# Sorted experts behind attention: high parts of the up weights by way of DRAM, three tile tables, 39 tiles

**Profile.** The page is one execution under the profiler, slowest core; times in us unless marked ns, Lnnn a source line. Parts: engine busy times, 40 slices in busy tenths (PEclk is TensorE's granted clock), DMA queues, the critical chain, the costliest instruction groups (busy, mean ns, idle before and its releaser), DMA issues.

```text
span 457.2 us, 14652 instructions
## 1 busy us (share of the span) xinstructions
PE 401.4 (88%) x6026; PEld 332.2 (73%) x6026; DVE 286.6 (63%) x784; ACT 244.2 (53%) x511; POOL 245.3 (54%) x278
## 2 busy tenths in 40 slices
PE   8989999899999999999999999996866775398990
PEld 4667788788887887888788888876755665187870
DVE  3486677487667647865865786688983646134540
ACT  5556556566664566666555666653642352034440
POOL 4342335546736573764558376363674565246772
PEclk9999999999999999999999999998986998579996
DMA  8900100011011000100200010010121132323420
GB/s 269 309 16 24 50 3 24 27 36 61 2 47 49 27 24 26 55 19 27 69 26 24 4 49 2 26 48 2 40 58 48 37 105 86 114 81 100 117 68 0
DMA packets 22530, 25.18 MB, mean 55 GB/s; under 512 B 2707, under 2 KB 17685, under 8 KB 22464
## 3 DMA queue, kind: packets, MB, share of 16 engines
q1 hardware_dynamic: 19072, 17.47, 12.9%
q0 software_dynamic: 2864, 6.50, 4.0%
q10 hardware_dynamic: 528, 0.26, 0.2%
HBM read 16.67 MB, written 8.08 MB: 54 GB/s over the span
## 4 chain that ended last, share of the span: by engine, by line
PE 72%; DVE 11%; ACT 5%; issue 4%; DMA 3%; SPq 2%; POOL 1%; POOLq 0%; DVEq 0%
PE bank L603 19%; PE bank L666 11%; PE bank L611 10%; PE bank L655 7%; PE bank L621 6%; PE bank L844 6%; PE bank L634 6%; PE bank L825 3%; PE bank L682 1%; PE bank L833 1%; ACT turned L962 1%; DMA qk<-sorted_rows 1%; DVE top L1139 1%; DVE soft L1140 1%; DVE x_lo L1158 1%
## 5 line engine op out<-in xcount | busy, mean ns | idle before, releaser
L488 POOL TENSOR_TENSOR soft<-soft,inv 128x1024 f32<-128x1024 f32 x32 | 61.7, 1930 | 93.1 <-DVE inv L1146 93.1
L949 ACT COPY qk<-bank 128x512 f32<-128x512 f32 x104 | 60.5, 584 | 32.8 <-PE bank L603 30.3
L666 PEld LDWEIGHTS bank<-wo_sb,attended 128*128 128x128 f32 x512 | 68.2, 198 | 10.6 <-DVE values L1154 4.3
L666 PE MATMUL bank<-wo_sb,attended 128*128 128x128 f32 x512 | 69.7, 283 | 5.0 <-DVE values L1154 4.1
L611 PE MATMUL bank<-rounded 128*128 128x512 f32 x192 | 62.8, 427 | 6.5 <-ACT dot L972 1.6
L967 ACT COPY attended<-bank 128x512 f32<-128x512 f32 x64 | 34.4, 589 | 60.0 <-PE bank L655 60.0
L1139 DVE TENSOR_REDUCE top<-bank 128x8 f32<-128x512 f32 x64 | 43.8, 684 | 32.6 <-PE bank L621 32.5
L603 PE MATMUL bank<-rounded,parts 128*128 128x512 f32 x192 | 58.1, 416 | 1.5 <-ACT qk L949 1.2
L603 PE MATMUL bank<-x_hi,parts 128*128 128x512 f32 x128 | 53.2, 425 | 0.2 <-ACT qk L949 0.2
L1145 DVE TENSOR_REDUCE total<-soft 128x16 f32<-128x1024 f32 x32 | 38.9, 1215 | 16.9 <-ACT soft L958 16.9
L611 PEld LDWEIGHTS bank<-rounded 128*128 128x128 f32 x192 | 31.3, 189 | 20.8 <-issue 7.4
(11 more groups left out here) (165 smaller groups left out, 717.1 us busy)
## 6 DMA issues: line engine op xcount, KB each, us to landing
qk<-sorted_rows SPq DMA_DIRECT2D x40, 130.0 KB, 2.1
ctxT<-ctx_t SPq DMA_DIRECT2D x8, 256.0 KB, 2.7
upw<-up_w SPq DMA_DIRECT2D x1, 2048.0 KB, 12.5
xin<-x SPq DMA_DIRECT2D x7, 256.0 KB, 2.9
xres<-x SPq DMA_DIRECT2D x7, 256.0 KB, 2.8
sorted_rows<-pad_row SPq DMA_DIRECT2D x8, 130.0 KB, 1.9
out<-qk,numbers POOLq DMA_INDIRECT x40, 2.3
values<-wk SPq DMA_DIRECT2D x2, 256.0 KB, 4.6
```

Source lines behind the costliest of these rows:

```text
L488: nc.gpsimd.tensor_tensor(rows_of, rows_of, inv[:, b2].unsqueeze(2).to_broadcast([P, HEADS, SEQ]), ALU.mult).then_inc(normed, 1)
L666: last = mm(Y_BANK[:, 0:D], attended[:, b2, j, :], wo_sb[:, j, :], start=(j == 0), stop=(j == PAIRS - 1), skip_group_check=True)
L949: copy(qk[:, par, u, :], bank[:]).then_inc(unit_act_out, 1)
```

**Timings so far.**

| | before |
|---|---|
| time, median of 3 (lowest, highest) | 458.86 us (453.76, 458.91) |
| the profiled execution: its own time, its span | 458.87 us, 457.2 us |
| TensorE busy, share of the span | 401.4 us, 88% |
| VectorE busy | 286.6 us, 63% |
| ScalarE busy | 244.2 us, 53% |
| GpSimd busy | 245.3 us, 54% |
| TensorE clock granted, 340 to 350 us | 0.51 |
| TensorE clock granted, 380 to 400 us | 0.67 |
| TensorE clock granted, whole span | 0.951 |

**Computes.**

```python
x = x + xattn(layernorm(x), ctx, ctx, Wq, Wk, Wv, Wo)   # 16 heads of 64, a softmax over 64 keys
z = layernorm(x)
xn = z * scale * rsqrt(mean(z ** 2) + 1e-6)
ids = argmin(dist2(xn, centroids))                      # 8 experts
for e in range(8):
    a, g = split(xn @ up_w[e])                          # 128 -> 2 x 256
    y = (a * silu(g)) @ down_w[e]                       # 256 -> 128
    out = where(ids == e, y, out)
x = x + out + z
```

**Change tried.** The up weights are split in eight pieces of 512 columns in groups 1 to 4. ScalarE rounds a piece into a small buffer, SyncE stores it to a DRAM array `up_high`, and GpSimd subtracts it from the weights in place, which gives the low parts. Once the last projection of the last group is done, one load brings the high parts back in the place of `parts`. There are three tile tables: tiles 0 to 11 after five groups (made in group 6), 12 to 19 after seven groups, and 20 to 38 after the last. There are 39 tiles instead of 40, 20 row buffers instead of 8, and the token number is stored as an integer in the row. In the last group the order of the work changes on all engines and ScalarE takes the second half of the values. The pads are stored by SyncE and ScalarE, four each.

```diff
-FB = 8
-FT = 40
-EARLY = 16
-EARLY_GROUPS = 6
+FB = 20
+FO = 8
+FT = TILES + EXPERTS - 1
+EARLY = (12, 20)
+EARLY_GROUPS = (5, 7)
-UP_PIECES = 4
+UP_PIECES = 8
...
-        up_lo = from_room([1, EXPERTS * 2 * HID])[:, 0].bitcast(F32R)
+        up_lo = upw[:].bitcast(F32R)
+        up_piece = fxT[:].rearrange("p a n -> p (a n)")
+        def piece_of(g, t):
+            return 2 * (g - 1) + t // 2 if 1 <= g <= UP_PIECES // 2 and t % 2 == 0 else None
...
+            def up_stored(n):
+                if n is not None:
+                    sp.wait_ge(up_split, n + 1)
+                    sp.dma_start(up_high[:, n * UP_PIECE:(n + 1) * UP_PIECE],
+                                 up_piece.bitcast(F32)).then_inc(up_hi_stored, 16)
...
+            sp.wait_ge(up_hi_stored, 16 * UP_PIECES)
+            sp.wait_ge(unit_ready, UNITS * GROUPS)
+            sp.dma_start(up_hi.bitcast(F32), up_high[:, :]).then_inc(up_hi_in, 16)
             def rows_in(j):
                 b = j % FB
                 if j >= FB:
-                    sp.wait_ge(fout_done, j - FB + 1)
-                    sp.wait_ge(numbers_taken, j - FB + 1)
+                    sp.wait_ge(stored[(j - FB) % FO], 16 * ((j - FB) // FO + 1))
...
+            sp.wait_ge(scores_ready, TILES - TPG)
+            for j in range(EARLY[0]):
                 rows_in(j)
+            sp.wait_ge(tiles_found, 2)
+            sp.wait_ge(scattered, 16 * (TPG * EARLY_GROUPS[1] + 1))
+            for j in range(EARLY[0], EARLY[1]):
+                rows_in(j)
             sp.wait_ge(pads_found, 1)
-            for e in range(EXPERTS):
+            for e in range(EXPERTS // 2):
...
             def store(q):
-                    settle_p(2).then_inc(settled, 1)
+                    settle_p(2 + j)
...
             store(0)
             residual(last, par)
-            for q in range(1, 4):
-                store(q)
+            store(1)
+            store(2)
             scatter(last, par)
...
             for t in range(TPG):
                 scores(t, par)
+                if t < TPG - 1:
+                    context_values(t + 1, par, 0)
                 project(s - 2, b2, 0)
-                project(s - 2, b2, 1)
-                if t < TPG - 1:
-                    context_values(t + 1, par, 0)
                 turn_probs(s - 1, 1 - b2, 0)
                 turn_probs(s - 1, 1 - b2, 1, KV_BANK[0])
...
+                if q == 4:
+                    turn_normed(last, par, T_BANK)
                 if q == 5:
-                    turn_normed(last, par, T_BANK)
+                    ranks(last, T_BANK)
+                if q == 6:
+                    counts(GROUPS, T_BANK)
...
+                    if t == 1 and g == GROUPS - 2:
+                        whole_tiles(EARLY[0])
+                    if t == 2 and g == GROUPS - 2:
+                        name_tiles(0, EARLY[0])
+                        use_tiles(EARLY[0])
...
+                if q == 3:
+                    take_counts(2, Y_BANK)
+                    whole_tiles(EARLY[1] - EARLY[0])
+                    name_tiles(EARLY[0], EARLY[1] - EARLY[0])
+                    use_tiles(EARLY[1] - EARLY[0])
                 if q == 6:
                     other_tiles()
```

More of the change, by code:

```diff
@@ L36 @@
 NO_TOKEN = 1 << 20
-FB = 8
-FT = 40
-EARLY = 16
-EARLY_GROUPS = 6
-assert EARLY_GROUPS * TPG - EXPERTS + 1 > EARLY and TILES + EXPERTS - 1 <= FT
-LAG = 4
-FPAIRS = FT // 2
+FB = 20
[3 more added lines that the diff above has]
+EARLY_GROUPS = (5, 7)
+assert all(g * TPG - EXPERTS + 1 >= n for n, g in zip(EARLY, EARLY_GROUPS))
+FPAIRS = (FT + 1) // 2
+LATE = 2 * FPAIRS - EARLY[1]
 UNITS = HEADS
@@ L168, in xattn_ffn @@
         pad_row = sb("pad_row", [P, ROW])
-        tile_no = sb("tile_no", [P, FT])
-        tile_e = sb("tile_e", [P, FT])
-        tile_r = sb("tile_r", [P, FT])
+        tile_no = sb("tile_no", [P, LATE])
+        tile_e = sb("tile_e", [P, LATE])
+        tile_r = sb("tile_r", [P, LATE])
         pair_e = sb("pair_e", [P, FPAIRS + 4])
@@ L188, in from_room @@
             return room[:, taken[0] - n:taken[0]].rearrange("p (a b) -> p a b", a=shape[0])
-        up_lo = from_room([1, EXPERTS * 2 * HID])[:, 0].bitcast(F32R)
+        up_lo = upw[:].bitcast(F32R)
         frow = from_room([FB, ROW])
[L192 to L197, removed]
+        fout = from_room([FO, D])
+        done, done_n = (xln[:].rearrange("p t d -> p (t d)")[:, n * 2 * P:n * 2 * P + LATE * EXPERTS]
+                        .rearrange("p (a b) -> p a b", b=EXPERTS) for n in range(2))
+        fxT = sb("fxT", [P, 2, 2 * P], F32R)
+        fxT_hi, fxT_lo = fxT[:, 0], fxT[:, 1]
+        up_piece = fxT[:].rearrange("p a n -> p (a n)")
         gate = ctxT[:, 0].rearrange("p (n h) -> p n h", n=2)
@@ L275, in xattn_ffn @@
         up_split = sem("up_split")
-        up_pool_rest = sem("up_pool_rest")
-        up_dve_rest = sem("up_dve_rest")
+        up_rest = sem("up_rest")
+        up_hi_stored = sem("up_hi_stored")
+        up_hi_in = sem("up_hi_in")
         up_ready = sem("up_ready")
@@ L284, in xattn_ffn @@
         fout_done = sem("fout_done")
-        numbers_taken = sem("numbers_taken")
-        settled = sem("settled")
-        stored = [sem(f"out{k}_stored") for k in range(FB)]
+        stored = [sem(f"out{k}_stored") for k in range(FO)]
         block = es.enter_context(nc.Block())
@@ L294, in groups, with of_pair @@
                 group(g, g % 2, g > 0)
+        def piece_of(g, t):
+            return 2 * (g - 1) + t // 2 if 1 <= g <= UP_PIECES // 2 and t % 2 == 0 else None
+        def of_pair(q):
+            return range(min(2, FT - 2 * q))
         def wait_unit(eng, g, u):
@@ L375, in _ @@
             sp.wait_ge(tiles_found, 1)
-            sp.wait_ge(scattered, 16 * (TPG * EARLY_GROUPS + 1))
-            for j in range(EARLY):
+            sp.wait_ge(scattered, 16 * (TPG * EARLY_GROUPS[0] + 1))
+            sp.wait_ge(scores_ready, TILES - TPG)
[4 more added lines that the diff above has]
+            for j in range(EARLY[0], EARLY[1]):
                 rows_in(j)
             sp.wait_ge(pads_found, 1)
-            for e in range(EXPERTS):
+            for e in range(EXPERTS // 2):
                 row = sp.value_load(pad_i[0:1, e:e + 1], min_val=0, max_val=EXPERTS * REGION - P)
                 sp.dma_start(table[bass.ds(row, P), :], pad_row[:]).then_inc(padded, 16)
-            sp.wait_ge(tiles_found, 2)
+            sp.wait_ge(tiles_found, 3)
             sp.wait_ge(padded, 16 * EXPERTS)
             sp.wait_ge(scattered, 16 * (TILES + 1))
-            for j in range(EARLY, FT):
+            for j in range(EARLY[1], FT):
                 rows_in(j)
+            for b in range(FO):
+                sp.wait_ge(stored[b], 16 * ((FT - 1 - b) // FO + 1))
         @block.gpsimd
@@ L494, in residual @@
                 nc.gpsimd.tensor_tensor(rows[:, par, :, D:2 * D], x2[:, par], xl[:], ALU.add).then_inc(base_done, 1)
-                nc.gpsimd.tensor_copy(rows[:, par, :, ID_AT:ID_AT + 1],
+                nc.gpsimd.tensor_copy(rows[:, par, :, ID_AT:ID_AT + 1].bitcast(U32),
                                       token_f[:].unsqueeze(2)).then_inc(base_done, 1)
@@ L511, in split_up @@
             def split_up(n):
[L512 to L515, removed]
+                if n is not None:
+                    pool.wait_ge(up_split, n + 1)
+                    r = slice(n * UP_PIECE, (n + 1) * UP_PIECE)
+                    nc.gpsimd.tensor_tensor(up_lo[:, r], upw[:, r], up_piece.bitcast(F32),
+                                            ALU.subtract).then_inc(up_rest, 1)
             def group(g, par, has_prev):
@@ L534, in group @@
                         scatter(g - 1, 1 - par)
+                    split_up(piece_of(g, t))
             groups(group)
@@ L568, in _ @@
             residual(last, par)
-            for q in range(1, 4):
+            store(1)
+            store(2)
+            scatter(last, par)
+            for q in range(3, FPAIRS):
                 store(q)
-            scatter(last, par)
-            for q in range(4, FPAIRS):
-                store(q)
-            for b in range(FB):
-                pool.wait_ge(stored[b], 16 * (FT // FB))
         @block.tensor
@@ L658, in attend, with project @@
                 last.then_inc(o_ready, 1)
-            def project(s, b2, half):
+            def project(s, b2, half, then=None):
                 if half == 0:
@@ L665, in project @@
                 for j in range(4 * half, 4 * half + 4):
+                    if then is not None and j == PAIRS - 1:
+                        then()
                     last = mm(Y_BANK[:, 0:D], attended[:, b2, j, :], wo_sb[:, j, :],
@@ L788, in group @@
                     next_values(0)
+                    if t == 0 and g == GROUPS - 2:
+                        pe.wait_ge(shifted, 2 * s + 1)
+                        counts(EARLY_GROUPS[0], S_BANK[0])
                     next_unit(3)
@@ L795, in group @@
                         ranks(g - 1, S_BANK[0])
```

(116 more changed lines are left out.)

109 lines of the change are left out of this document (47 added, 62 removed).

**Effect.** The edit saved 2.9% of the run time.

The changed kernel takes 444.23 us (median; 441.42 to 444.92), the kernel before 458.88 us (453.76 to 461.38) on the same chip. The ratio is 0.9705, with a 95% interval of 0.9612 to 0.9799: 14.65 us, 3% less. The profiled execution of the changed kernel took 444.18 us, with a span of 442.3 us.

What follows compares the result with a forecast made beforehand. TensorE was taken to pace groups 1 to 6, and waits to bound the end. Terms -3 + 6 + 7.6 - 4 + 5.4 + 1.6 + 3 + 2 gave 18.6 us less, so 440 us, range 428 to 451.

Steps and rivals of the forecast that it cites:

- 3 us lost in the groups: Groups 1 to 6, paced by TensorE: added ScalarE copies, GpSimd subtractions and the first tile table cost 3 us.
- 6 us won in the last group and its turn: Last group and turn into the experts: weight splitting, first tile table and three value copies leave VectorE, 6 us gained.
- 7.6 us for the row wait: Experts' stage: TensorE's 5.59 us wait for the first padded row tile and the second tile's 2 us go, 7.6 gained.
- 4 us lost to the middle table: Experts' stage: the added middle tile table, a chain like the second table's, costs 4 us more.
- 5.4 us for the row buffers: Experts' stage: twenty row buffers remove a 3.87 us load wait and 1.5 us of issue before it, 5.4 us gained.
- 2 us for the wait on the choice of experts: Onehot wait: fewer holes take 2 us off it.
- 1.6 us for the 40th tile: Experts' stage: dropping tile 40, half a pair, saves 1.6 us.
- 3 us for the clock: Fewer holes keep the clock up, 3 us gained.

**Why the prediction was right, and which of its steps were not.**

440 us were predicted, within 428 to 451; 444.23 were measured, against 458.88 for the kernel before. In what follows, pair q is the q-th pair of row tiles in the experts' stage, counted from 0, tile 26 is the third tile of group 6, and a lead is what the trace of the changed kernel is ahead of the trace before at the same work. Faster by over 2%, given 0.84, is what the median says, though the interval of the ratio ends at 0.9799, close by that bound.

The main cause of the gain is the hand-over from the early tiles to the late ones. From the start of pair 7 to that of pair 13 the trace went from 37.4 to 26.0 us. With the old hand-over put back (16 early tiles, eight row buffers with their old release, the pads on one queue) the kernel took 452.21 us, 8.0 us more, and TensorE waited 4.08 us for the first late row again. The second cause is the weights' splitting, which left the last group: put back there, the kernel took 449.0 us, 4.8 us more. By the ratios to the kernel before, timed beside each, the two are 6.4 and 5.2 us. The intervals of these ratios (0.9747 to 0.9941 and 0.9738 to 0.9899) overlap the changed kernel's (0.9612 to 0.9799), so either size is sure only to a few us. Both together make 12.8 of the 14.65 us, if they add up.

They aren't the whole account. Against them stand new waits: between pair 3 and pair 7 the lead fell from 3.8 to 0.3 us. Of the 11.5 us gained from pair 7 to pair 13, some 2.6 us stayed when the old hand-over was put back, and no run shows what they are. And 3.2 us more were gained behind the start of the last pair: 1.1 us up to the last addition (5.6 us instead of 6.7), 0.4 up to GpSimd's last store, and 1.6 behind that store, where the span of the kernel before ends 8.7 us after its start and that of the changed kernel, and of every run made from it, 7.2 us. What shortened this tail isn't known. The new order of the work in the last group, the copies of values moved to ScalarE and the 39th tile as the last weren't tried by themselves.

Step by step:

- **3 us lost in the groups**, by the passes that split the weights there and the first tile table. The prediction took GpSimd for 25 to 28 us busy of 40; the row has 23.66. The splitting itself costs nothing that can be measured there: with it taken out, tile 26 started at 282.1 us, and with it at 282.57 and, in another run, at 279.4. The loss is the first tile table, made in group 6. It makes one step 16.9 us long instead of 11.0, with the granted clock at 0.73 from 290 to 300 us, and the last group's first tile 8.7 us late.
- **6 us won in the last group and its turn.** 9.6 us were won in the group and 3.2 us by pair 1. The largest piece is not a gain: with the table put back into the last group the kernel took 443.7 us against 444.23, so its stall only changed place. Net of it, the prediction's -3 and +6 met a lead of 4.1 us at pair 1, 3 expected. But 3.2 of the 4.1 us came from pair 0 to pair 1, where it was mostly the clock: the granted clock from 340 to 350 us was 0.51 before and 1.00 after, and TensorE's busy time in that pair fell from 7.8 to 5.5 us.
- **7.6 us for the row wait, by 20 early tiles, two pad queues and earlier places.** Right in kind: the wait of 5.59 us is gone, though the wait for the second row was 1.03 us and not 2. From pair 7 to pair 9 the trace gained 9.9 us, 6.6 up to the start of pair 8 and 3.3 in pair 8 itself, which took 7.5 us at a granted clock of 0.52 before and 4.2 us at 0.70 after. The last group's places did not come a pair earlier: its scatter starts at 378.5 us, against 379.1 before. The 20 early tiles alone are worth 3 us (447.3 us with 16): the pads' two queues bring the first late row to TensorE at 392.35 us, when it would ask at about 391.5.
- **4 us lost to the middle table.** It stopped TensorE for 3.53 us, about as expected, and the last table's wait stayed (4.51 us for 5.28).
- **5.4 us for the row buffers.** This is the term that was mis-sized. It was read from the chain of waits, a load of 3.87 us and its issue, but the chain names what was followed, not what TensorE lost: the pair there was only 1.6 us longer than its neighbours (419.8 - 415.0 = 4.8 us, against 3.2), since the load ran beside the pair in front. The buffers matter in another way. With eight of them, 20 early loads hold SyncE so long that the pads start 10.9 us later, and the kernel took 450.06 us; and with eight of them under the changed release rule, where a load waits for a store to land, 467.39 us. So 8 buffers cost 5.8 us, near the 5.4 forecast, but by another path: the forecast's size is right there by luck.
- **2 us for the wait on the choice of experts.** That wait did go (2.5 us before pair 6), but another of the same length came, which the prediction hadn't seen. The scatter of the group before the last comes later, from 353.1 to 358.0 us where it ran from 344.7 to 349.6. Behind it GpSimd takes the last group's root, VectorE waits 2.63 us for it, and TensorE stands 4.94 us, 2.42 more than before. The next stall with it, of the middle table, took the lead from 3.8 us at pair 3 to -4.0 at pair 5; the 2.42 and the 3.53 us are most of that.
- **1.6 us for the 40th tile.** From the start of the last pair to the last addition the trace gained 1.1 us, and 0.4 us more up to GpSimd's last store. No run has the tile back.
- **3 us for the clock** weren't isolated by a run; the mean granted clock rose from 0.951 to 0.968. The rows show it at two places that other terms count as well, in pair 0 (2.3 us less busy time) and in pair 8 (3.3 us less in all).

So the total came 4 us short of the forecast, and its steps missed by more than that and partly cancelled. By the trace, 5.4 us stood for a stretch that gave 1.6, and a wait of 2.4 us was new; 2.3 us more than the 7.6 forecast at the row wait made up for a part. This is a reading of two traces, in which the terms overlap, and not a measured sum.

The release rule has a price of its own. The result stores on GpSimd take 2.3 us from issue to landing in the median, and the row loads 2.2 us, so a buffer that comes free only with the store's landing is held for both. The Trainium skill, "DMA: Bandwidth & Descriptors", section "Anatomy of one DMA — SWDGE (gpsimd) path", puts the fixed part of a DMA on that path at about 2.0 us, most of it the confirmation of the write. The 2.3 us of the stores agree.

**What to carry to other kernels.**

A chain of waits names what to follow, not what to subtract: before a load's duration goes into a sum, compare the step around it with its neighbours. A larger early set, the buffers that let its loads be issued and the queue that stores the pads behind them are one thing: taking back the larger set alone cost 3 us, the buffers alone 5.8, and all three 8.0. When a stall is moved into another stage, look at the milestones on both sides of it; here a chain that takes VectorE 3.4 us where nothing holds it up cost the step around it 5.9 us in its new place and 5.5 in its old one.

**What the runs showed of the hardware.**

VectorE's instructions on a few columns can be as long as GpSimd's beside them. In the first tile table, four instructions of 8 to 96 columns took 0.98, 0.64, 0.84 and 0.94 us while GpSimd ran 1.04 to 1.27 us instructions, and each ended within about 0.1 us of GpSimd's; with the table in the last group and GpSimd quiet, the same lines took 0.17, 0.17, 0.25 and 0.17 us, and the chain took 3.4 instead of 6.1 us. Instructions with one input were held as well as those with two; the reductions between them were not (0.22 us beside GpSimd). The Trainium skill, "SBUF — State Buffer", section "SBUF: two separate sides", calls the port pair that the two engines share an exclusive lock, which whoever starts first holds for the whole instruction; on VectorE's side it is wanted by instructions in a two-port mode or with two inputs in SBUF. By that rule the held instructions should end with GpSimd's, and the trace agrees: 284.80 us for 284.78, and 285.99 for 285.96.

TensorE's granted clock was low behind waits: after the one of 4.51 us that ended at 388.25 us it was 0.50 up to 393 us, the lower of its two levels (1.2 GHz for 2.4), and the up matmuls took 0.63 us; in the next pair they took 0.39 us. Between 400 and 420 us, without a wait, the granted clock was 1.00 and each pair took 3.2 us.

TensorE's sequencer has waits of its own that differ from run to run: inside the score matmuls of two tiles between 130 and 185 us the changed kernel shows 2.6 us of them, and the run with the table put back, which is the same program up to there, 0.2 us. That is most of the 3.2 us by which their tiles 26 differ, and so the 2.0 us that the changed kernel is behind the kernel before at tile 26 aren't laid to the change.
